# Expert-tile tables inside the encoder and the recurrence, zero rows stored by SP, paired scatters, later weight loads

### What does this kernel compute?

```python
x = _layernorm(x + _L0_attn_ref(x, ...))            # 16 heads, MLP inside
x = _layernorm(x + _L0_xattn_ref(x, ctx_1024, ...)) # windowed cross attention
x = _layernorm(x + _L0_ffn_ref(x, ...))    # 8 experts, each token goes to 2: silu(g) * v, then W3
x = _layernorm(x + _L1_attn_ref(x, ...))   # causal attention with rope
x = _layernorm(x + _L1_xattn_ref(x, ctx_1024, ctx_1024, ...))  # 128 steps of a recurrence
x = _layernorm(x + _L1_ffn_ref(x, ...))    # 8 experts, each token goes to 1: gelu, times its probability
```

### What was edited?

Both table phases are gone. Their chain of VectorE instructions is now a function that runs at the end of VectorE's part of the encoder and of the recurrence, and their tiles are allocated by those phases. The zero rows are written by SP, as eight plain stores at row numbers read into a register, and no longer by eight indirect DMAs of GpSimd. The decoder loads the four parts of the expert weights behind the activations of batches 9, 12, 15 and 18 and the recurrence's inputs behind batch 21, and has three drains where it had eight. The recurrence issues its scatters in pairs behind two of every four norms, and its fourth drain stands at n = 27 and not at n = 31.

```diff
+def sp_pads(sp, c, t, sorted_rows):
+    sp.wait_ge(t["free_ready"], 1)
+    for e in range(EXPERTS):
+        row = sp.value_load(t["free"][0:1, e:e + 1], min_val=0, max_val=EXPERTS * REGION - P)
+        sp.dma_start(sorted_rows[bass.ds(row, P), :], c["zeros"][:]).then_inc(t["padded"], 16)
+    sp.wait_ge(t["padded"], 16 * EXPERTS)
+
+def dve_table(nc, dve, c, kept, t):
...
+    nc.vector.tensor_copy(t["free"][:], kept["taken"][:]).then_inc(t["free_ready"], 1)
+    step(nc.vector.tensor_tensor(need_f[:], kept["taken"][:], c["row_base"][:], ALU.subtract))
...
+    step(nc.vector.tensor_copy(kept["out_rows"][:, 0:BATCH, :].rearrange("p n k -> p (n k)"), out_f[:]))
...
# encoder, SP
+            sp_pads(sp, c, table, scr["sorted0"])
# encoder, end of VectorE
+            dve.wait_ge(r["rows_ready"], LEAD + TURNS)
+            dve_table(nc, dve, c, keep["route0"], table)
...
-def phase_table(nc, c, kept, tag, sorted_rows):
...
-            step(nc.vector.tensor_scalar(pad_f[:], kept["taken"][:], c["part_iota"][:], None, ALU.add))
-            nc.vector.tensor_copy(pad[:], pad_f[:]).then_inc(pad_ready, 1)
...
-            pool.wait_ge(pad_ready, 1)
-            for e in range(EXPERTS):
-                nc.gpsimd.indirect_dma_start(out=sorted_rows, out_offset=bass.IndirectOffsetOnAxis(ap=pad[:, e:e + 1], axis=0),
-                                             in_=c["zeros"][:], in_offset=None).then_inc(padded, 16)
-            pool.wait_ge(padded, 16 * EXPERTS)
...
# decoder, SP
-            sp.wait_ge(joined4, 1)
-            load_experts(sp, keep, experts1, d, ("s_w1", "s_w2", "s_b1", "s_b2"))
             for b in range(4, BATCH):
                 load(b)
-                if b == 8:
+                if b in (9, 12, 15, 18):
+                    load_experts(sp, keep, experts1, d, ("s_w1", "s_w2", "s_b1", "s_b2"), (b // 3 - 3,))
+                if b == 21:
                     load_recur(sp, recur, d, scr)
...
# decoder, GpSimd
+                if (b := due(tick, -26)) is not None and b in (12, 22):
+                    pool.drain()
                 if (b := due(tick, -25)) is not None:
                     gather(b)
-                if (b := due(tick, -28)) is not None and b % 4 == 3:
+                if tick == 104:
                     pool.drain()
...
# recurrence, SP
+            sp_pads(sp, c, table, scr["sorted1"])
             for k in range(RING):
                 sp.wait_ge(x6_saved[k], 16 * len(range(k, TILES, RING)))
...
# recurrence, GpSimd
-                if n >= 8:
-                    scatter(n - 8)
-                if n % 8 == 7:
+                if n >= 8 and n % 4 < 2:
+                    scatter(n - n % 4 - 8 + 2 * (n % 4))
+                    scatter(n - n % 4 - 7 + 2 * (n % 4))
+                if n in (7, 15, 23, 27):
                     pool.drain()
             for n in range(TILES - 8, TILES):
                 scatter(n)
...
# recurrence, end of VectorE
-            chain.wait(taken)
+            dve.wait_ge(rows_ready, TILES // SLOTS)
             dve.sem_inc(gaps_ready, 1)
+            dve_table(nc, dve, c, kept, table)
             dve.wait_ge(weighed, 1)
...
# program
-            phase_table(nc, c, keep["route0"], "t0", scr["sorted0"])
...
-        phase_table(nc, c, keep["route1"], "t1", scr["sorted1"])
```

More of the change, by code:

```diff
@@ L399, in pool_scattered, with table_buffers, sb @@
         pool.sem_inc(r["rows_free"], 1)
+def table_buffers(nc, ctx, kept, tag):
+    def sb(name, shape, dt=F32):
+        return ctx.enter_context(nc.sbuf_tensor(f"{tag}_{name}", shape, dt))
+    tiles, n_rows = kept["tiles"], BATCH * kept["picks"]
+    return dict(need_f=sb("need_f", [P, EXPERTS]), need_i=sb("need_i", [P, EXPERTS], I32), need=sb("need", [P, EXPERTS]),
+                free=sb("free", [P, EXPERTS], I32), end=sb("end", [P, EXPERTS]), last=sb("last", [P, 1]),
+                tile=sb("tile", [P, tiles]), past=sb("past", [P, tiles, EXPERTS]),
+                weighed=sb("weighed", [P, tiles, EXPERTS]), expert=sb("expert", [P, tiles]), first=sb("first", [P, tiles]),
+                row=sb("row", [P, tiles]), shift=sb("shift", [P, EXPERTS]), jump=sb("jump", [P, EXPERTS]),
+                over=sb("over", [P, n_rows, EXPERTS]), moved=sb("moved", [P, n_rows]), out_f=sb("out_f", [P, n_rows]),
+                free_ready=ctx.sem(f"{tag}_free_ready"), padded=ctx.sem(f"{tag}_padded"), step=ctx.sem(f"{tag}_step"))
@@ new lines, in sp_pads, with step @@
+def sp_pads(sp, c, t, sorted_rows):
[5 more added lines that the diff above has]
+def dve_table(nc, dve, c, kept, t):
+    tiles, n_rows = kept["tiles"], BATCH * kept["picks"]
+    need_f, need_i, need, end, last, tile, past, weighed = (
+        t[n] for n in ("need_f", "need_i", "need", "end", "last", "tile", "past", "weighed"))
+    expert, first, row, shift, jump, over, moved, out_f = (
+        t[n] for n in ("expert", "first", "row", "shift", "jump", "over", "moved", "out_f"))
+    count = [0]
+    def step(ins):
+        ins.then_inc(t["step"], 1)
+        count[0] += 1
+        dve.wait_ge(t["step"], count[0])
+    ones = c["one_row"][:, 0:EXPERTS]
+    nc.vector.tensor_copy(t["free"][:], kept["taken"][:]).then_inc(t["free_ready"], 1)
+    step(nc.vector.tensor_tensor(need_f[:], kept["taken"][:], c["row_base"][:], ALU.subtract))
+    step(nc.vector.tensor_scalar_add(need_f[:], need_f[:], float(P - 1)))
+    step(nc.vector.tensor_copy(need_i[:], need_f[:]))
+    step(nc.vector.tensor_scalar(need_i[:], need_i[:], 7, None, ALU.arith_shift_right))
+    step(nc.vector.tensor_copy(need[:], need_i[:]))
+    step(nc.vector.tensor_tensor_scan(end[:], ones, need[:], 0.0, ALU.mult, ALU.add))
+    step(nc.vector.tensor_scalar_add(last[:], end[:, EXPERTS - 1:EXPERTS], -1.0))
+    step(nc.vector.tensor_scalar(tile[:], c["iota_tiles"][:, 0:tiles], last[:], None, ALU.min))
+    step(nc.vector.tensor_tensor(past[:], bcast(tile[:], EXPERTS), repeat(end[:], tiles), ALU.is_ge))
+    step(nc.vector.reduce_sum(expert[:], past[:], AX.X))
+    step(nc.vector.tensor_tensor(weighed[:], past[:], repeat(need[:], tiles), ALU.mult))
+    step(nc.vector.reduce_sum(first[:], weighed[:], AX.X))
+    step(nc.vector.tensor_tensor(tile[:], tile[:], first[:], ALU.subtract))
+    step(nc.vector.tensor_scalar_mul(row[:], expert[:], float(REGION)))
+    step(nc.vector.scalar_tensor_tensor(out=row[:], in0=tile[:], scalar=float(P), in1=row[:],
+                                        op0=ALU.mult, op1=ALU.add))
+    nc.vector.tensor_copy(kept["tile_expert"][:], expert[:])
+    nc.vector.tensor_copy(kept["tile_row"][:], row[:])
+    step(nc.vector.tensor_tensor(shift[:], end[:], need[:], ALU.subtract))
+    step(nc.vector.scalar_tensor_tensor(out=shift[:], in0=shift[:], scalar=float(P), in1=c["row_base"][:],
+                                        op0=ALU.mult, op1=ALU.subtract))
+    nc.vector.tensor_copy(jump[:, 0:1], shift[:, 0:1])
+    step(nc.vector.tensor_tensor(jump[:, 1:EXPERTS], shift[:, 1:EXPERTS], shift[:, 0:EXPERTS - 1], ALU.subtract))
+    rows = kept["rows"][:, 0:BATCH, :].rearrange("p n k -> p (n k)")
+    step(nc.vector.tensor_tensor(over[:], bcast(rows, EXPERTS), repeat(c["row_base"][:], n_rows), ALU.is_ge))
+    step(nc.vector.tensor_tensor(over[:], over[:], repeat(jump[:], n_rows), ALU.mult))
+    step(nc.vector.reduce_sum(moved[:], over[:], AX.X))
+    step(nc.vector.tensor_tensor(out_f[:], moved[:], rows, ALU.add))
+    nc.vector.memset(kept["weights"][:, BATCH:, :], 0.0)
+    nc.vector.memset(kept["out_rows"][:, BATCH:, :], 0)
+    step(nc.vector.tensor_copy(kept["out_rows"][:, 0:BATCH, :].rearrange("p n k -> p (n k)"), out_f[:]))
@@ L508, in phase_encode @@
         links, buffers_set = sem("links"), sem("buffers_set")
+        table = table_buffers(nc, ctx, keep["route0"], "t0")
         block = ctx.enter_context(nc.Block())
@@ L1167, in expert_buffers, with load_experts @@
                  down=sb("down", [P, EXPERTS, down, P]), down_b=sb("down_b", [P, EXPERTS, P]))
-def load_experts(sp, keep, e, d, names):
+def load_experts(sp, keep, e, d, names, parts=(0, 1, 2, 3)):
     up, down, up_b, down_b = names
[L1173 to L1176, removed]
+    for part in parts:
+        tile, src = ((e["up"], d[up]), (e["down"], d[down]), (e["up_b"], d[up_b].partition_broadcast(P)),
+                     (e["down_b"], d[down_b].partition_broadcast(P)))[part]
+        sp.dma_start(tile[:], src).then_inc(keep["experts_loaded"], 16)
 def phase_experts(nc, c, keep, kept, e, tag, gated, sorted_rows, out_rows, loaded):
@@ L1850, in phase_recurrent @@
         links, pool_links = sem("links"), sem("pool_links")
+        table = table_buffers(nc, ctx, kept, "t1")
         block = ctx.enter_context(nc.Block())
```

### Where does the old version spend its time?

The page is one execution under the profiler, slowest core; times in us unless marked ns, Lnnn a source line. Parts: engine busy times, 40 slices in busy tenths (PEclk is TensorE's granted clock), DMA queues, the critical chain, the costliest instruction groups (busy, mean ns, idle before and its releaser), DMA issues. The chain is left out here.

```text
span 1520.5 us, 32562 instructions
## 1 busy us (share of the span) xinstructions
PE 1219.3 (80%) x9948; PEld 800.8 (53%) x9949; DVE 1117.9 (74%) x3371; ACT 792.9 (52%) x2147; POOL 551.4 (36%) x814
## 2 busy tenths in 40 slices
PE   4799999999999998734898579989998799639910
PEld 2456666666666665422555345555554577527710
DVE  3578788888888887636888579999997466437744
ACT  2677878787878786411222146666666354312200
POOL 1223335353535353342000165555541145520055
PEclk9999999999999999856999789999999699669965
DMA  7000000010000000001222450000000001112133
GB/s 272 17 14 14 16 16 31 16 32 15 30 16 29 8 22 8 17 33 45 64 64 64 151 174 22 24 24 22 22 9 2 6 28 38 36 41 58 52 85 90
DMA packets 82999, 65.59 MB, mean 43 GB/s; under 512 B 11440, under 2 KB 77744, under 8 KB 81968
## 3 DMA queue, kind: packets, MB, share of 16 engines
q1 hardware_dynamic: 71552, 46.13, 9.7%
q0 software_dynamic: 6656, 13.64, 2.8%
q10 hardware_dynamic: 4656, 4.10, 0.8%
HBM read 40.76 MB, written 23.07 MB: 42 GB/s over the span
## 5 line engine op out<-in xcount | busy, mean ns | idle before, releaser
L609 PE MATMUL e_bank_turned<-c_matrices,e_probs 128*128 128x128 f32 x1024 | 165.0, 285 | 17.2 <-ACT e_probs_t L841 9.8
L841 ACT ACTIVATE e_probs_t<-e_bank_turned 128x512 f32<-128x512 f32 x256 | 155.1, 606 | 16.6 <-PE e_bank_turned L609 15.1
L545 POOL TENSOR_TENSOR e_rstd<-e_var_eps,c_minus_half 128x1 f32<-128x1 f32 x128 | 71.3, 578 | 250.2 <-DVE e_var_eps L877 249.8
L963 DVE TENSOR_REDUCE e_neg_max<-e_bank_scores 128x4 f32<-128x512 f32 x160 | 109.6, 685 | 48.9 <-PE e_bank_scores L652 48.5
L609 PEld LDWEIGHTS e_bank_turned<-c_matrices,e_probs 128*128 128x128 f32 x1024 | 115.9, 145 | 40.9 <-issue 17.0
L1247 PE MATMUL m_wide<-up,m_rowsT 128*128 x224 | 120.0, 618 | 8.9 <-issue 8.3
L619 PE MATMUL e_bank_mix<-e_probs_t,e_values 128*32 128x128 f32 x2048 | 111.4, 290 | 15.9 <-ACT e_probs_t L841 15.6
L800 ACT ACTIVATE e_probs<-e_scores,e_neg_max 128x128 f32<-128x128 f32 x384 | 123.3, 410 | 1.1 <-DVE e_neg_max L999 1.1
L1697 ACT ACTIVATE d_probs_t<-d_bank_turned 128x512 f32<-128x512 f32 x128 | 77.4, 604 | 64.2 <-PE d_bank_turned L1582 63.6
L795 ACT ACTIVATE e_probs<-e_scores 128x512 f32<-128x512 f32 x128 | 82.1, 642 | 42.0 <-DVE e_scores L996 41.4
L548 POOL TENSOR_TENSOR e_k_by_place<-e_q_k_k,c_matrices 128x512 f32<-128x512 f32 x64 | 66.7, 1042 | 102.6 <-DVE e_q_k_k L1007 102.6
(11 more groups left out here) (313 smaller groups left out, 3197.4 us busy)
## 6 DMA issues: line engine op xcount, KB each, us to landing
m_rows<-scratch_sorted SPq DMA_DIRECT2D x112, 64.0 KB
scratch_expert_out<-m_y SPq DMA_DIRECT2D x112, 64.0 KB
e_x_in<-in_x SPq DMA_DIRECT2D x32, 64.0 KB, 1.8
e_ctx_in<-in_ctx SPq DMA_DIRECT2D x32, 64.0 KB, 2.0
up<-in_m_wgv SPq DMA_DIRECT2D x1, 2048.0 KB
up_b<-in_m_bgv SPq DMA_DIRECT2D x1, 2048.0 KB
scratch_ctxT<-e_xT_ctxT SPq DMA_DIRECT2D x32, 64.0 KB
scratch_x<-e_x SPq DMA_DIRECT2D x32, 64.0 KB, 1.7
```

The source lines that it names most:

```text
L609: last = nc.tensor.transpose(turned_bank[:, j * P:(j + 1) * P], pr[k % 3][:, j, :], c["ident"][:])
L841: nc.scalar.activation(pt[k % 2][:], turned_bank[:], ACT.Copy).then_inc(probs_t_ready, 1)
L963: nc.vector.tensor_reduce(nmax[k % 4][:], bank, AX.X, ALU.max, negate=True).then_inc(max_ready, 1)
```

### How long did it take before?

| what | value |
|---|---|
| median of 3 runs | 1523.59 us |
| profiled execution, own time | 1522.29 us |
| profiled execution, span | 1520.5 us |
| PE busy | 1219.3 us (80%) |
| DVE busy | 1117.9 us (74%) |
| ACT busy | 792.9 us (52%) |
| POOL busy | 551.4 us (36%) |
| DMA moved | 65.59 MB, 43 GB/s over the span |

### What was expected?

The change was taken to act at three places where VectorE, TensorE and ScalarE mostly wait: both boundaries and the decoder's start. Gains 14 + 13 + 10 - 2 = 35 us gave 1489 us, range 1474 to 1506.

### Did it help?

| | before | changed |
|---|---|---|
| median | 1521.85 us (1519.33 to 1526.02, 4 runs) | 1484.26 us (1483.26 to 1486.33, 4 runs) |
| profiled execution, span | 1520.5 us | 1484.5 us |

A forecast was written before the change was run, and what follows sets the result against it.

The forecast's parts named there:

- First boundary: After the encoder: first fetch of expert rows about 5.1 us behind the token scatters, at 686 and not 700.13; gain 14 us.
- Second boundary: After the recurrence: SP's stores take 8 us from 1326.13, fetch near 1340 and not 1352.85; gain 13 us.
- Decoder: Decoder's start: without the weight loads 3 to 4 us of VectorE's gather waits left, drains go too; gain 10 us.
- Giving back 2 us: Loads in the decoder's steady stretch and a few disturbed recurrence steps, two scatters in one slot, cost 2 us.
- The other side: Decoder loads stall VectorE about 35 us, paired scatters delay the recurrence 15 us: 1547 us; slower given 0.03.

### Why the prediction held, and where a step missed

**Main cause.** The kernel is 37.6 us faster because eight zero-row writes and a table no longer stand between the last token scatter and the experts' first rows. At the two boundaries the path from the last row numbers to the first fetch fell from 29.08 to 16.21 us and from 26.72 to 13.10 us, 26.5 us of the 36.0 by which the profiled executions differ. With only this part of the change the kernel was 30.6 us faster (ratio 0.9806, 0.9786 to 0.9827). It takes both halves of it. With SP writing the zero rows but the phase kept, the boundaries gained 2.0 and 2.3 us. With the phase gone but GpSimd still writing the zero rows, the kernel took 1503.08 us, 18.8 us more than the changed one, and the boundaries kept 0.4 and 6.1 us of their gain; 3.2 of the 6.1 are a last scatter that starts earlier. The decoder gave the other 12.9 us of the 36.0, and the recurrence took 3.3 back.

**First boundary: the fetch follows the last scatter by about 5.1 us, gain 14.** Right in mechanism: 5.2 us. The gain was 12.9, since the eight scatters started over 10.0 us where they had taken 8.9: beside VectorE's table three of them took 1.51, 1.28 and 1.22 us where 0.96 was usual, and each ended 0.04 to 0.11 us behind a reduction of VectorE. SP's eight stores took 8.50 us beside the same table, and its eight row loads, with no table beside them, 8.37. The section "SWDGE vs HWDGE vs iDMA" of "DMA: Bandwidth & Descriptors" in the Trainium skill says that GpSimd writes the descriptors of its own DMAs into SBUF, that VectorE locks it out of there while VectorE runs in a 2-port mode, and that DMAs issued by SP are immune to this. The trace agrees that it was GpSimd's DMAs which stretched; the VectorE instructions beside them were tensor-tensor operations and reductions of 0.69 to 0.76 us, and no run shows that they ran in that mode. Beside those of 0.49 us at the second boundary the scatters kept to 0.96 us.

**Second boundary: SP's stores end last, fetch near 1340, gain 13.** Right in mechanism: SP's stores took 8.38 us and were issued by 1313.97 while the last scatter had started at 1308.53, gain 13.6. The size is partly luck, for two terms were off and offset each other: the first store came 1.3 us behind the last row numbers, where nothing was allowed for, and the fetch 3.4 us behind the last store, where 5 to 7 us were. The prediction counted pairing and fewer drains as bringing the last scatter forward. The recurrence has four drains as before, the last of them four norms earlier; with it and the pairs the last scatter comes 3.3 us sooner behind the last row numbers, and that is worth nothing. With single scatters and the drain put back the kernel took 1483.89 us against 1484.26.

**Decoder: 10 us, all at the start, loads and drains together, nothing in the steady stretch.** This step missed. The start gave 7.5 us, and it was the loads: with the loads moved alone the batch-8 join came 6.8 us earlier, with the drains changed alone it came 1.8 us later. Of VectorE's 15.8 us of waits for gathered rows 8.0 were left, where 3 to 4 were estimated (which would have made 12 us and not the 10 of the sum). The other 5 us lay in the steady stretch, where the prediction had no term for the drains. There a drain stood behind a batch's gathers and ahead of the next addition, and held GpSimd for 2.0 to 2.7 us. The cost was not that another engine waited for that addition: VectorE's idle time was 0.39 us per batch before and 0.36 now. GpSimd's late addition and multiplication fell beside VectorE's join, and seven instructions of it took up to 1.13 us where 0.34 was usual, 4.4 us in all between batches 8 and 28, which became 4.3 us shorter. Each ended 0.08 to 0.15 us behind the GpSimd instruction beside it. The four profiled kernels with the old drains have five to seven such instructions, the four with the new drains none. With the new drains a batch took 8.84 us for 9.06, and 8.83 with the drains changed alone.

Two of the three drains that are left stand ahead of the gathers, behind that multiplication, where GpSimd sits idle for 2.8 us in every batch, and no batch with one of them took longer. This speaks for the place of a drain and not only the number, but no run changed the one without the other.

**Giving back 2 us, by disturbed steps of the recurrence.** The size is near, the cause was not. Paired scatters disturbed no step: from step 24 to 112 the kernels kept their distance to 0.1 us, and with single scatters step 24 came as late. The 3.3 us given back are TensorE's clock at the start of the recurrence, at 0.50 for some 37 us where it had been for 21 of the first 25, less 0.9 us at the end. The prediction had no term for the clock. Over the eight kernels profiled step 24 comes in the order of the time at the lower clock: 20.7 us of it and step 24 at 35.44 us, 27.0 and 37.13, 32.1 and 38.48, 37.4 and 40.02 are four of the eight pairs. What decides the time at the lower clock stays open. The four kernels with the loads at the decoder's start had 20.7 to 27.0 us of it (recurrence 142.9 to 145.6 us), the four with the moved loads 31.1 to 37.4 us (146.2 to 147.6). That points at the loads, but each kernel was profiled once, and the last of the moved loads were issued over 100 us before the recurrence. The section "What's actually happening" of "TensorE: Matmul & The Clock Gate" in the Trainium skill says that the number of matmuls run at the low clock differs between runs of the same kernel. No kernel was profiled twice here, so the runs cannot tell such chance from an effect of the change.

**The other side: the moved loads stall VectorE for about 35 us, and each pair of scatters delays the recurrence by one scatter, 15 us.** Neither came. With four parts and the recurrence's inputs behind batches 9 to 21 a batch took 8.85 us, against 8.84 over batches 8 to 31, and the pairs cost no step anything. (There are twelve pairs, which at 1.08 us make 13 us.)

**Open.** The parts do not add up to the microsecond: 30.6 (tables), 6.7 (loads) and 2.9 (drains) make 40.2, for 37.6 together. The two kernels in which only the zero rows or the tables changed had a decoder shorter by 3.5 and 2.8 us, in which no instruction differs. In them batches 8 to 31 took 2.3 and 2.1 us less than in the kernel before, with five stretched instructions of VectorE and not seven, and the start 0.8 and 0.7 us less. So what the old drains cost depends on where GpSimd's late work falls, and some of the 5 us may be this. Why it fell otherwise in the kernel before stays open.

### What carries over to other kernels?

A short phase between two big ones costs what its slowest queue costs plus the boundary, here 10 us of GpSimd writes. Moving its arithmetic alone gained some 3 us a boundary, as long as the writes stayed in that queue, and moving the writes alone gains little until they overlap something. A drain holds up what follows it: look at the engine's idle time before its first instruction behind the drain, and put the drain where the engine sits idle anyway. Even where the delay is made up, look at what the late instructions now run beside, and compare the durations of single instructions of the other engine, not only its waits: here VectorE was busy 96% of the time, and a part of that was stretched instructions. In this kernel large loads were free where the pipeline was full and its buffers ran ahead, and cost 7 us at its start, where each gather is waited for.

### What did the runs show of the hardware?

- A small indirect DMA holds GpSimd for 0.96 us and comes every 1.27 us; a plain store of the same 128 rows at a row number read from SBUF takes SP 1.05 us (8.38 us for eight).
- A drain behind gathers cost GpSimd 2.0 to 2.7 us with the DMA engines about 10% busy; with the loads moved alone the wait was 4.2 us once, where a 2 MB part issued at 913.70 us kept the DMA engines 90% busy (915 to 920 us).
- VectorE's join instructions on 128x128 float32 (0.34 us) took up to 1.13 us beside a GpSimd tensor operation of 0.72 or 1.04 us and ended 0.08 to 0.15 us behind it.
- 9 MB of loads put into the running decoder cost nothing there that can be seen; the same loads at its start delayed it by 7 us.
- Around the recurrence's start, where TensorE was busy for 2.6 of 9 us, the granted clock fell to 0.50. It stayed there for 21 us of the recurrence's first 25 in one kernel and for 37 us in another, with the same matmuls; step 24 came 4.2 us later in the second. In those 37 us of the second TensorE was busy for 32.5.
